# A convolution with sampled neighbours: its tap weights in 32x32 tiles, and three products in one bank

## The chip, the cores and the metric

The kernel runs on the 8 cores of one Trainium2 chip, as one program on all of them. Each core computes 64 of the 128 channels of one of the 4 images. The metric is the device time in microseconds of the slowest core, for the whole program. Three runs of the kernel before took 487.66, 488.85 and 489.08 us; the median is 488.85.

A core has five engines with a queue of instructions each: TensorE (PE in the profile, with its weight loads as PEld), VectorE (DVE), ScalarE (ACT), GpSimd (POOL) and SyncE (SP), which here only sends DMA requests. Each engine works through its queue in order; the kernel sets all waits between engines by hand, as semaphores.

## The reference

The input x has 4 images, 128 channels and 128 by 128 pixels, in float32. Two layers follow each other.

The first layer changes only the last 32x32 patch of each image. Up to four rounds of a small attention are computed on the patch, until a statistical test on projected values stops it.

The second layer is a bottleneck with a deformable 3x3 convolution:

```
y  = relu(group_norm(conv1x1(x, w1)))             # 128 -> 32 channels
off = conv3x3(y, w_off)                           # 18 planes: (dy, dx) for 9 taps
for tap (ky, kx):                                 # sample y between pixels
    py = row + ky + dy[tap];  px = column + kx + dx[tap]
    sampled[tap] = bilinear(y, py, px)            # zero outside the image
h  = einsum(sampled, w_def)  (+ y)                # 9 taps x 32 channels -> 32
out = relu(group_norm(conv1x1(h, w3)) + x)        # 32 -> 128 channels
```

The bilinear weights are made as triangles, max(0, 1 - |distance|), in each direction. All that is summed is float32, apart from the offsets, which pass through three bfloat16 parts.

## The kernel before

The program has three phases. Phase 1 streams x in, makes y and the patch. Phase 2, which the change is about, computes the second layer as long as no offset is larger than one pixel; a flag tells afterwards whether that held, and phase 3 is a general way for the case in which it did not.

Phase 2 cuts the 128 rows of the image into 8 chunks of 16 rows (`CHUNKS`). The 128 columns lie on the partitions as 4 strips of 28 columns and a rest of 16, each strip with the 32 channels or the 32 neighbouring columns on 32 partitions. So a tile of 512 columns holds the 16 x 28 main pixels and 4 x 16 pixels of the rest, for 4 strips at once.

For each chunk these things happen:

- **conv** (`fill`, lines 1025 to 1033): the 3x3 convolution for the offsets, on 96 partitions of `shifted`, into the bank `ps_side`. ScalarE copies it to `x36` (line 940), GpSimd cuts it into three bfloat16 parts (`cut`, lines 903 to 916), and SP places these parts (`place_cuts`) as `pxd` and `pyd`.
- **d and y** (`offsets`, lines 1039 to 1045): for each of the 9 taps, one matmul spreads the distance in x into the bank `ps_d`, one the offset in y into `ps_y`. ScalarE reads `ps_d` once (`distance`, line 956) and `ps_y` twice (`fall`, lines 961 and 962). VectorE and GpSimd make three weighted planes per tap from that (lines 1117, 901, 1133, 1127 and 1125).
- **sample** (`sample`, lines 1060 to 1083): three taps with the same ky are a set. A set has two steps, an even one for the blocks of pixels 0 and 1, an odd one for 2 and 3. Every matmul takes 32 rows and gives 32 rows: four strips are four row tiles, and the two blocks of a pair go to two different column tiles and to two banks of `ps_v`. ScalarE copies the result to `vs` (`keep`, line 968).
- **tap weights** (`add_taps`, lines 1047 to 1058): 128x128 matmuls with a matrix that holds the 32x32 tap weights four times, in the places that fit the strips, and zeros elsewhere. They add up over 9 taps in the bank `ps_sum`. VectorE adds y to that and leaves `sums` (`add_up`, line 1149).
- **h** (line 1036): two matmuls with w3 per chunk, into `ps_side`. ScalarE spreads each to its rows in `h_all` (lines 947 and 949), VectorE counts the statistics (`count`).

There are 48 steps, numbered n. The order of the work on PE is written out at lines 1085 to 1103. The uses of `ps_side` are put into steps by `CONV_STEP` and `H_STEP` (lines 75 and 76) through `uses(n)`; the tap weights of step n - 2 are done in step n; d and y run 4 to 6 taps ahead of the sample. ScalarE's order for a step (lines 991 to 1003) is: d and y of the first tap, keep the samples of the step before, empty `ps_side`, d and y of the second tap if there is one. SP's order is at lines 852 to 868.

## Time and profile before

| what | us |
|---|---|
| median of three runs | 488.85 |
| the profiled execution | 485.98 |
| its span on the slowest core | 484.4 |
| PE busy in the span | 378.9 |
| VectorE busy | 317.9 |
| ScalarE busy | 229.4 |
| GpSimd busy | 120.7 |

The profile shows one execution on the slowest core. Its own time is that of the execution, not of the median. "Busy" counts the time in which an engine executes something. A row of a group gives a line of the kernel, the engine, what is written and read, the shapes, the count, the busy time and the mean time of one instruction; matmuls overlap each other, so their count times their mean can be above their busy time. A float32 matmul is shown as two instructions. A row of a timeline gives the start in us from the start of the span, the time from the first start to the last end of the merged instructions, the engine, the line and the instruction; in brackets stand an idle time ahead of it and what ended that. Ends of matmuls are modelled, so I take times between two starts.

### The profile page before, as it was taken

To read this page: it belongs to the slowest core of one execution; us is meant where nothing else is said; L and a number is where in the kernel's file an instruction comes from. 1 tells how busy PE (TensorE), PEld (TensorE's weight loads), DVE (VectorE), ACT (ScalarE), POOL (GpSimd) and SP (SyncE) were. 2 spreads that over 40 slices of the span, in tenths; PEclk is the share of its full clock that TensorE was granted. 3 is DMA by queue.
4 is the path that set the end of the run, shared out by engine and by line. 5 is a ranking of instruction groups with operands and counts; after the bars stand their busy time and mean duration, and the time that the engine had idled before them with its cause. 6 is when DMAs were issued, how large, how long until landed. Compare 5 with 4: busy or idle time off the path is not lost.

```text
span 484.4 us, 18600 instructions; the slowest of 8 cores (478.2 to 484.4 us)
## 1 busy us (share of the span) xinstructions
PE 378.9 (78%) x8232; PEld 248.2 (51%) x8232; DVE 317.9 (66%) x588; ACT 229.4 (47%) x506; POOL 120.7 (25%) x128
## 2 busy tenths in 40 slices
PE   0865969696746238799999999999999999999300
PEld 0322535343312103578678677687687777878100
DVE  0224637374474728979779788797797897961281
ACT  1301304022202334556856856768568578672281
POOL 5000000501100013535244252272352542420000
PEclk9997979889785856999999999999999999999655
DMA  8996999989800581281802704406208021000056
GB/s 239 323 322 215 286 318 259 332 272 312 245 0 1 111 181 23 45 173 34 165 5 47 141 3 92 95 11 131 49 21 167 3 66 26 5 3 5 0 145 204
DMA packets 60917, 61.48 MB, mean 127 GB/s; under 512 B 34032, under 2 KB 49456, under 8 KB 60320
## 3 DMA queue, kind: packets, MB, share of 16 engines
q1 hardware_dynamic: 59792, 56.97, 45.0%
q0 software_dynamic: 464, 2.79, 1.7%
q8 instruction: 66, 1.08, 0.9%
q10 hardware_dynamic: 576, 0.48, 0.3%
q14 instruction: 19, 0.16, 0.1%
HBM read 51.33 MB, written 6.46 MB: 119 GB/s over the span
## 4 chain that ended last, share of the span: by engine, by line
PE 47%; DVE 5%; ACT 5%; SPq 3%; issue 3%; POOL 1%; DMA 1%; POOLq 0%; DVEq 0%; ACTq 0%
PE ps_v L1081 20%; PE ps_sum L1055 14%; PE ps_d L1043 3%; PE ps_side L1036 3%; PE ps_side L1027 3%; PE ps_y L1045 3%; SPq L849 2%; DVE h_all L1217 2%; ACT h_all L947 2%; SPq L855 1%; ACT away L956 1%; ACT ady L962 1%; ACT ydown L961 1%; DMA pxd<-cuts 1%; DVE xres L1163 1%
## 5 line engine op out<-in xcount | busy, mean ns | idle before, releaser
L1081 PE MATMUL ps_v<-planes,xT 32*32 32x252 f32 (+5 forms) x5376 | 122.4, 301 | 0.0
L901 POOL TENSOR_SCALAR hatp<-hat 128x512 f32<-128x512 f32 x72 | 67.8, 942 | 190.6 <-DVE hat L1117 184.1
L1081 PEld LDWEIGHTS ps_v<-planes,xT 32*32 32x32 f32 x5376 | 96.9, 104 | 32.3 <-issue 14.2
L1055 PEld LDWEIGHTS ps_sum<-vs,wbd 128*128 128x128 f32 x576 | 77.7, 190 | 7.4 <-ACT vs L968 0.8
L1055 PE MATMUL ps_sum<-vs,wbd 128*128 128x140 f32 (+2 forms) x576 | 78.0, 285 | 1.1 <-issue 0.6
L956 ACT ACTIVATE away<-ps_d 128x512 f32<-128x512 f32 x72 | 43.4, 603 | 69.1 <-PE ps_d L1043 68.9
L1117 DVE TENSOR_SCALAR hat<-away 128x512 f32<-128x512 f32 x72 | 41.2, 572 | 48.2 <-ACT away L956 48.1
L1133 DVE SCALAR_TENSOR_TENSOR planes<-ydown,hat 128x512 f32<-128x512 f32 x72 | 65.7, 912 | 0.7 <-ACT ady L962 0.6
L1127 DVE SCALAR_TENSOR_TENSOR planes<-ady,hat 128x512 f32<-128x512 f32 x72 | 55.3, 767 | 0.0
L1125 DVE SCALAR_TENSOR_TENSOR planes<-ydown,hatp 128x512 f32<-128x512 f32 x72 | 49.5, 687 | 0.5 <-POOL hatp L901 0.5
L968 ACT ACTIVATE vs<-ps_v 128x504 f32<-128x504 f32 (+1 forms) x96 | 42.7, 512 | 7.1 <-PE ps_v L1081 7.1
L961 ACT ACTIVATE ydown<-ps_y 128x512 f32<-128x512 f32 x72 | 42.9, 596 | 4.9 <-DVE planes L1125 4.5
L407 PE MATMUL ps_y<-xr,w_in 128*32 128x480 f32 x256 | 41.3, 681 | 4.2 <-issue 2.8
L962 ACT ACTIVATE ady<-ps_y 128x512 f32<-128x512 f32 x72 | 43.4, 603 | 0.0
L1043 PE MATMUL ps_d<-pxd,sel 128*128 128x512 bf16 x72 | 28.9, 401 | 15.1 <-DMA pxd<-cuts 13.4
L531 DVE BATCH_NORM_STATS2 y2stat<-ps_y 128x6 f32<-128x480 f32 x32 | 21.1, 660 | 20.2 <-PE ps_y L407 19.7
L1045 PE MATMUL ps_y<-pyd,sel 128*128 128x512 bf16 x72 | 28.5, 396 | 4.5 <-ACT ady L962 3.6
L947 ACT ACTIVATE h_all<-ps_side 64x224 f32<-64x224 f32 x64 | 22.5, 352 | 13.4 <-PE ps_side L1036 12.9
L426 PE MATMUL ps_k<-patch,proj 128*32 128x512 f32 x32 | 16.7, 650 | 14.1 <-DMA others<-in_patches 14.1
L319 POOL COPY shifted<-xres 32x2286 f32<-32x2286 f32 (+1 forms) x3 | 6.3, 2086 | 82.2 <-ACT xres L342 82.1
L342 ACT ACTIVATE xres<-ps_y 128x256 f32<-128x256 f32 x16 | 6.2, 385 | 42.3 <-PE ps_y L416 42.3
L1027 PE MATMUL ps_side<-shifted,w 96*32 96x448 f32 x192 | 23.6, 588 | 3.1 <-ACT shifted L976 3.1
(216 smaller groups left out, 436.6 us busy)
## 6 DMA issues: line engine op xcount, KB each, us to landing
xr<-in_x SPq DMA_DIRECT2D x16, 1920.0 KB, 14.3
shifted<-xd_padded SPq DMA_DIRECT2D x21, 320.0 KB, 5.1
xres<-in_xown SPq DMA_DIRECT2D x16, 256.0 KB, 4.1
out<-h_all SPq DMA_DIRECT2D x14, 256.0 KB, 4.1
xw<-xd_padded SPq DMA_DIRECT2D x28, 80.0 KB, 3.7
xd_padded<-xres SPq DMA_DIRECT2D x4, 520.0 KB, 7.3
others<-in_patches SPq DMA_DIRECT2D x1, 1536.0 KB, 12.4
h_all<-in_sel POOLq DMA_DIRECT2D x1, 1152.0 KB, 7.7
```

Of the source, the lines that this page charges most:

```text
L901: in_turn(nc.gpsimd.tensor_scalar(hatp[:, s % 2, :], hat[:, s % 2, :], -1.0, 1.0, ALU.mult, ALU.mult), hatp_ready, s + 1)
L956: nc.scalar.activation(away[:, s % 2, :], ps_d[:, :], ACT.Abs).then_inc(away_ready, 1)
L961: nc.scalar.activation(ydown[:, s % 2, :], ps_y[:, :], ACT.Copy)
L962: nc.scalar.activation(ady[:, s % 2, :], ps_y[:, :], ACT.Abs).then_inc(y_ready, 1)
L968: done = nc.scalar.activation(vs[:, V_AT[g]:V_AT[g + 1]], ps_v[:, g, 0:K * WIDTHS[g]], ACT.Copy)
L1043: nc.tensor.matmul(ps_d[:, :], sel2[:, 0, k, :], pxd[:, t % 2, :], start=True, stop=True).then_inc(d_filled, 1)
L1045: nc.tensor.matmul(ps_y[:, :], sel2[:, 1, k, :], pyd[:, t % 2, :], start=True, stop=True).then_inc(y_filled, 1)
L1055: mm = nc.tensor.matmul(ps_sum[:, SUM_AT[g]:SUM_AT[g + 1]], wbd[:, TURN[g], K * ky + kx, :], vs[:, V_AT[g] + kx * WIDTHS[g]:V_AT[g] + (kx ...
L1081: mm = nc.tensor.matmul(out[IC * quad:IC * quad + IC], xT[part, t % 2, at + r * WINDOW:at + (r + 1) * WINDOW], moving, start=(r == i0 + ky ...
L1125: nc.vector.scalar_tensor_tensor(target, ydown[:, s % 2, :], 0.0, hatp[:, s % 2, :], ALU.max, ALU.mult).then_inc(planes_ready, 1)
L1127: nc.vector.scalar_tensor_tensor(target, ady[:, s % 2, :], -1.0, hat[:, s % 2, :], ALU.add, ALU.mult)
L1133: nc.vector.scalar_tensor_tensor(target, ydown[:, s % 2, :], 0.0, hat[:, s % 2, :], ALU.min, ALU.mult)
```

## The change

The change does six things in phase 2.

1. The table of tap weights is 32 wide instead of four times 32 with zeros (`wtap` for `wbd`). `add_taps` does a whole set at once, as 24 matmuls of 32x32: for each kx and each row tile, one for the columns 0 to 231 and one for the columns 232 to 511. These two classes of columns have different column tiles and different banks: `ps_sum` has two banks now. The order of the columns changes for that: the 64 columns of the rest stand first.
2. The tap weights of a set are done 4 steps after its first step, in even steps alone.
3. For the second bank of `ps_sum`, `ps_side` is given up: conv and h go into the bank of d. So PE waits for ScalarE's read of d ahead of conv and h (`away_ready`), and for the emptying of conv and h ahead of d (`side_drained`).
4. The kept samples have two buffers of a whole set.
5. conv and h stand in other steps, all odd: conv of chunk t (from 2) in step 6 (t - 1) - 5, h of chunk t in steps 6 t + 9 and 6 t + 11. On VectorE the adding up stands one tap later and the statistics five taps later; the adding up has three instructions.
6. SP requests the rows for the next convolution ahead of placing the cuts.

```diff
-TURN = (0, 1, 0, 1)
+TURN = (0, 1, 1, 0)
+COLUMNS_AT = (64, 232, 372, 0)
+REGULAR_AT = GROUP * EDGE
+CLASSES = ((0, 232, 0), (232, BANK, 1))
...
-CONV_STEP = lambda t: max(0, 2 * K * (t - 1) - 2)
-H_STEP = 2 * K + 2
+CONV_STEP = lambda t: max(0, 2 * K * (t - 1) - 5)
+H_STEP = 2 * K + 3
...
-ADD_AT = TAPS + 5
+ADD_AT = TAPS + 6
+COUNT_AT = 5
...
-        vs = sb("vs", [C, K * BANK])
+        vs = sb("vs", [C, 2, K, BANK])
...
-        ps_sum = ctx.enter_context(nc.psum_tensor("ps_sum", [C, BANK], F32))
+        ps_sum = ctx.enter_context(nc.psum_tensor("ps_sum", [C, len(CLASSES), BANK], F32))
...
-        ps_side = ctx.enter_context(nc.psum_tensor("ps_side", [C, BANK], F32))
+        ps_side = ps_d
...
-                if (n - H_STEP - b) % (2 * K) == 0 and n >= H_STEP + b:
-                    found += [(("h", b), (n - H_STEP - b) // (2 * K))]
+                if (n - H_STEP - 2 * b) % (2 * K) == 0 and n >= H_STEP + 2 * b:
+                    found += [(("h", b), (n - H_STEP - 2 * b) // (2 * K))]
...
                 for t in range(LAST):
+                    if t + 2 <= LAST:
+                        load_shifted(t + 2)
                     place_cuts(t + 1)
                     if t + 2 <= LAST:
-                        load_shifted(t + 2)
                         load_strips(t + 2)
...
-                    at_least(act, taps_added, n - 1)
+                    at_least(act, taps_added, n // 2 - 1)
...
                 def fill(use):
                     (kind, n), t = use
                     at_least(pe, side_drained, NUMBER[use] - 1)
+                    at_least(pe, away_ready, placed["d"])
+                    placed["side"] = NUMBER[use]
...
                     at_least(pe, away_ready, s)
+                    at_least(pe, side_drained, placed["side"])
+                    placed["d"] = s + 1
...
-                    for g in PAIRS[pair]:
-                        for kx in range(K):
-                            mm = nc.tensor.matmul(ps_sum[:, SUM_AT[g]:SUM_AT[g + 1]], wbd[:, TURN[g], K * ky + kx, :],
-                                                  vs[:, V_AT[g] + kx * WIDTHS[g]:V_AT[g] + (kx + 1) * WIDTHS[g]],
-                                                  start=(ky == 0 and kx == 0 and g == 0), stop=False, skip_group_check=True)
+                    for kx in range(K):
+                        for r in range(4):
+                            for c, (lo, hi, turn) in enumerate(CLASSES):
+                                part, quad = slice(IC * r, IC * r + IC), (r - turn) % 4
+                                mm = nc.tensor.matmul(ps_sum[IC * quad:IC * quad + IC, c, lo:hi], wtap[part, K * ky + kx, :], vs[part, u % 2, kx, lo:hi],
+                                                      start=(ky == 0 and kx == 0), stop=False, skip_group_check=True)
...
-                    if n >= 2:
-                        add_taps(n - 2)
+                    if n % 2 == 0 and n >= 4:
+                        add_taps((n - 4) // 2)
```

On PE before, around the first h of a chunk, an even step reads so: d and y, the tap weights of the step before last, h into `ps_side`, d and y of the next tap, and the sample.

```order
L1043 MATMUL ps_d<-pxd,sel 128x512
L1045 MATMUL ps_y<-pyd,sel 128x512
L1055 MATMUL ps_sum<-vs,wbd 128x168 x3
L1055 MATMUL ps_sum<-vs,wbd 128x140 x3
L1036 MATMUL ps_side<-sums,w3r 128x512
L1043 MATMUL ps_d<-pxd,sel 128x512
L1045 MATMUL ps_y<-pyd,sel 128x512
L1081 MATMUL ps_v<-planes,xT 32x3x28 x8
```

The sample goes on behind the last row; the bank of h is not written again before the second h, in the step that follows.

With the change the first h of a chunk stands in an odd step, behind the end of the even step's sample. Its product is named after the bank, `ps_d`.

```order
L1091 MATMUL ps_v<-planes,xT 32x3x28 x8
L1053 MATMUL ps_d<-pxd,sel 128x512
L1055 MATMUL ps_y<-pyd,sel 128x512
L1044 MATMUL ps_d<-sums,w3r 128x512
L1091 MATMUL ps_v<-planes,xT 32x3x28 x4
L1091 MATMUL ps_v<-planes,xT 32x3x16 x4
```

d and h, which write the same bank, now stand one instruction apart, and the sample follows h.

The tap weights of the change end an even step's first half; these are the last two of the 24 matmuls and what follows.

```order
L1066 MATMUL ps_sum<-vs,wtap 32x232
L1066 MATMUL ps_sum<-vs,wtap 32x280
L1053 MATMUL ps_d<-pxd,sel 128x512
L1055 MATMUL ps_y<-pyd,sel 128x512
L1091 MATMUL ps_v<-planes,xT 32x3x28 x8
L1091 MATMUL ps_v<-planes,xT 32x3x56 x8
```

So small tiles, 128x128 tiles and small tiles follow each other within an even step, where before d, y and the tap weights were all 128x128.

On SP before, the queue in one chunk after the loads of x for the residual (`xres`) is: placing the cuts, the rows for the next convolution, the strips.

```order
L867 DMA xres<-in_xown 64x1024 x2
L849 DMA pxd<-cuts 27x1x512 x4
L849 DMA pyd<-cuts 27x1x512 x4
L827 DMA shifted<-xd_padded 32x20x128 x3
L838 DMA xw<-xd_padded 32x20x32
```

Now the rows come first.

```order
L870 DMA xres<-in_xown 64x1024 x2
L829 DMA shifted<-xd_padded 32x20x128 x3
L851 DMA pxd<-cuts 27x1x512 x4
L851 DMA pyd<-cuts 27x1x512 x4
L840 DMA xw<-xd_padded 32x20x32
```

The three requests no longer stand behind the wait for the cuts; they wait for the convolution of the chunk before alone.

## Rows read from the trace of the kernel before

**Rows 1.** Group of the page: line, operation, names, shapes, count | busy, mean | idle

```profile
L1081 PE MATMUL ps_v<-planes,xT 32*32 32x252 f32 (+5 forms) x5376 | 122.4, 301 | 0.0
```

**Rows 2.** Windows: stretch, length, busy PE, PEld, DVE, ACT, POOL, clock, DMA, GB/s

```profile
310.00:342.00 32.00, 31.85 (x810) 23.60 (x809) 27.61 (x42) 21.77 (x51) 13.38 (x13) 1.00 0.39 86
```

**Rows 3.** Chain of waits: start, length, what; one row a chunk

```profile
332.43 0.87 PE ps_side L1036 x2
...
365.46 0.87 PE ps_side L1036 x2
```

**Rows 4.** Timeline of PE in the steady part: start, length, what

```profile
332.27 1.02 PE L1036 MATMUL ps_side<-sums,w3r 128*128 128x512 f32 x2
333.13 0.38 PE L1043 MATMUL ps_d<-pxd,sel 128*128 128x512 bf16 x1
...
336.89 0.39 PE L1045 MATMUL ps_y<-pyd,sel 128*128 128x512 bf16 x1
...
343.82 0.96 PE L1027 MATMUL ps_side<-shifted,w 96*32 96x448 f32 x8
...
346.55 0.39 PE L1043 MATMUL ps_d<-pxd,sel 128*128 128x512 bf16 x1
...
347.09 2.76 PE L1081 MATMUL ps_v<-planes,xT 32*32 32x84 f32 x120
349.79 0.39 PE L1043 MATMUL ps_d<-pxd,sel 128*128 128x512 bf16 x1
...
350.23 1.49 PE L1055 MATMUL ps_sum<-vs,wbd 128*128 128x140 f32 x12
351.65 2.34 PE L1081 MATMUL ps_v<-planes,xT 32*32 32x84 f32 x104
353.92 0.39 PE L1043 MATMUL ps_d<-pxd,sel 128*128 128x512 bf16 x1
...
355.93 0.38 PE L1043 MATMUL ps_d<-pxd,sel 128*128 128x512 bf16 x1
```

**Rows 5.** Timeline of ACT in the steady part

```profile
328.00 1.02 ACT L968 ACTIVATE vs<-ps_v 128x504 f32<-128x504 f32 x2
...
333.33 0.71 ACT L947 ACTIVATE h_all<-ps_side 64x224 f32<-64x224 f32 x2 [0.43 <-PE ps_side L1036]
...
335.01 0.22 ACT L949 ACTIVATE h_all<-ps_side 64x64 f32<-64x64 f32 x1
...
336.23 0.60 ACT L962 ACTIVATE ady<-ps_y 128x512 f32<-128x512 f32 x1
...
354.35 0.60 ACT L956 ACTIVATE away<-ps_d 128x512 f32<-128x512 f32 x1 [1.66 <-PE ps_d L1043]
...
355.80 0.76 ACT L968 ACTIVATE vs<-ps_v 128x420 f32<-128x420 f32 x2
```

**Rows 6.** Timeline of PE at the start of phase 2

```profile
190.08 0.39 PE L1043 MATMUL ps_d<-pxd,sel 128*128 128x512 bf16 x1
...
204.62 0.39 PE L1043 MATMUL ps_d<-pxd,sel 128*128 128x512 bf16 x1 [1.32 <-DMA pyd<-cuts]
...
213.59 0.39 PE L1043 MATMUL ps_d<-pxd,sel 128*128 128x512 bf16 x1
```

**Rows 7.** DMA issues of the page: names, queue, count, KB each, us to landing

```profile
shifted<-xd_padded SPq DMA_DIRECT2D x21, 320.0 KB, 5.1
```

**Rows 8.** Timeline of POOL in phase 1, behind its table loads

```profile
130.94 2.10 POOL L324 CAST sel<-h_all 128x2304 bf16<-128x2304 f32 x1 [11.42 <-DMA wbd<-in_wbd]
```

**Rows 9.** Groups of VectorE's adding up, shapes kept apart

```profile
L1149 DVE TENSOR_TENSOR sums<-ps_sum,xw 128x448 f32<-128x448 f32 x8 | 4.9, 613 | 10.6 <-PE ps_sum L1055 10.6
...
L1151 DVE TENSOR_TENSOR sums<-ps_sum,xw 128x64 f32<-128x64 f32 x8 | 1.7, 209 | 0.0
```

**Rows 10.** Timeline of DVE: the last plane of two taps in a row

```profile
358.76 0.68 DVE L1125 SCALAR_TENSOR_TENSOR planes<-ydown,hatp 128x512 f32<-128x512 f32 x1
...
361.31 0.68 DVE L1125 SCALAR_TENSOR_TENSOR planes<-ydown,hatp 128x512 f32<-128x512 f32 x1
```

More of the change, by code:

```diff
@@ L791, in uses @@
             for b in range(2):
-                if (n - H_STEP - b) % (2 * K) == 0 and n >= H_STEP + b:
-                    found += [(("h", b), (n - H_STEP - b) // (2 * K))]
+                if (n - H_STEP - 2 * b) % (2 * K) == 0 and n >= H_STEP + 2 * b:
+                    found += [(("h", b), (n - H_STEP - 2 * b) // (2 * K))]
             return found
         FIRST_USES = [(("conv", 0), 0)]
-        LAST_USES = [use for n in range(STEPS, STEPS + 2 * K) for use in uses(n) if use[0][0] == "h" and use[1] <= LAST]
+        LAST_USES = [use for n in range(STEPS, STEPS + 2 * K + 6) for use in uses(n) if use[0][0] == "h" and use[1] <= LAST]
         USES = FIRST_USES + [use for n in range(STEPS) for use in uses(n)] + LAST_USES
@@ L1015, in _ @@
             def _(pe):
+                placed = {"d": 0, "side": 0}
                 def fill(use):
@@ L1148, in add_up @@
                     rows = xw[:, t % XW_SETS, :].rearrange("p (r j) -> p r j", j=WINDOW)
[L1149 to L1152 removed]
+                    nc.vector.tensor_tensor(sums[:, 0:REGULAR_AT].rearrange("p (r x) -> p r x", x=EDGE), ps_sum[:, 0, 0:REGULAR_AT].rearrange("p (r x) -> p r x", x=EDGE),
+                                            rows[:, ZROWS + HALO:ZROWS + HALO + GROUP, W - EDGE - EDGE_FROM:WINDOW - HALO], ALU.add)
+                    for c, (lo, hi, turn) in enumerate(CLASSES):
+                        lo = max(lo, REGULAR_AT)
+                        first, after = (lo - REGULAR_AT) // STRIDE, (hi - REGULAR_AT) // STRIDE
+                        done = nc.vector.tensor_tensor(sums[:, lo:hi].rearrange("p (r x) -> p r x", x=STRIDE), ps_sum[:, c, lo:hi].rearrange("p (r x) -> p r x", x=STRIDE),
+                                                       rows[:, HALO + first:HALO + after, HALO:HALO + STRIDE], ALU.add)
+                    done.then_inc(sums_ready, 1)
                 def count(t, b):
@@ L1191, in _ @@
                         add_up(t - 1)
-                    if k == 0 and t >= 2:
+                    if k == COUNT_AT and t >= 2:
                         count(t - 2, 0)
@@ L1554, in layout @@
     w36[..., 0:2 * TAPS] = woff.transpose(4, 2, 3, 1, 0).reshape(K, IC, K, 2 * TAPS)
-    wbd = np.zeros((4, IC, 2, TAPS, 4, IC), np.float32)
-    for q in range(4):
-        for n in range(2):
-            wbd[(q + n) % 4, :, n, :, q] = i["L1_conv_w_def"].reshape(IC, IC, TAPS).transpose(1, 2, 0)
+    wtap = np.tile(i["L1_conv_w_def"].reshape(IC, IC, TAPS).transpose(1, 2, 0), (4, 1, 1))
     quarters = np.arange(PIX).reshape(QUARTERS, QROWS // STEP_ROWS, STEP_ROWS, W)
```

37 lines of the change are left out of this document (16 added, 21 removed).

## Prediction

> **What bounds the kernel now.** I read the page's groups of instructions first, then busy time by stretches, the chain of waits, and last the timelines of single engines over one chunk. Phase 2 is the only phase that the change touches, but for one table load. In it TensorE is the bound: in 32 us of the steady part it is busy 31.85, VectorE 27.61, ScalarE 21.77, at granted clock 1.00, the higher level of 2.4 GHz [rows 2]. In the chain of waits the same piece, the matmul for h, comes back after 33.03 us, chunk by chunk [rows 3]; I call that the period. The PE timeline shows what fills it [rows 4]. One set of three taps, without convolution or h, runs from 346.55 to 355.93, 9.38 us: d and y with the switch to small tiles 0.54, first sample 2.70, d and y 0.44, tap weights of one pair 1.42 (switch included), second sample 2.27, d and y 0.44, tap weights of the other pair 1.57. Three sets are 28.14; the convolution adds 2.73 (343.82 to 346.55), the two h 0.86 each (332.27 to 333.13). That makes 32.59; the 0.44 that is left are short waits for ScalarE beside the h matmuls. So whatever shortens PE's own work shortens the period, until another wait ends last.
>
> **Tap weights.** Before, a set cost 1.42 + 1.57 = 2.99 us of 128x128 matmuls. Now it is 24 small ones: for each kx, four row tiles times two column tiles, 232 and 280 columns wide. How long they take is read from the sample, which has the same arrangement: two column tiles, two banks, four row tiles. There the longer column tile has 6 x 9 x 28 = 1512 columns in 2.70 us, and 5 x 9 x 28 = 1260 in 2.27, 1.79 and 1.80 ns a column, with the other column tile hidden beside it. That tiles really run side by side is seen in the group's row: 5376 matmuls of 301 ns mean are 1618 us of work in 122.4 us of busy time [rows 1]. The longer tile now has 3 x 280 = 840 columns: 840 x 1.80 = 1.51 us. Bounds: 1.50 from below; from above 3 x 512 x 1.80 = 2.76, where the two column tiles take turns. I take 1.51, since the nearest row is of the same form. The switch to small tiles (0.54 against 0.44 for d and y) is now paid three times a set instead of twice, the one beside the second sample having stood in the 1.42. A set becomes 0.54 + 1.51 + 0.54 + 2.70 + 0.54 + 2.27 = 8.10 us, 1.28 less. From the fifth sample on (214.1 us) before still has 22.5 sets of tap weights to do and the change 23, so this is 22.5 x 1.28 - 0.8 = 28.0 us less.
>
> **One bank for d, convolution and h.** All these uses now stand in odd steps, behind d and y and ahead of the second sample. Two waits are new.
> First, the use must wait until ScalarE has read d. With d at 0, ScalarE starts at 0.43 (353.92 to 354.35), reads 0.60 us, and PE goes on 0.06 after that (the read of 336.23 ends at 336.83, PE starts at 336.89): 1.09 [rows 4, 5]. y is through at 0.44, so PE stands for 0.65 us. Behind the waiting use stand the sample and all of PE.
> Second, the next d must wait until ScalarE has emptied the bank. An h matmul runs 1.09 to 1.95, the sample with its switch to 4.32. ScalarE meanwhile reads d and y (1.45 from the start of one to the next kind of work, 354.35 to 355.80), keeps the pair of samples (1.02), and only then empties h, 333.33 to 335.23, 1.90 us: 0.43 + 1.45 + 1.02 + 1.90 + 0.06 = 4.86 [rows 5]. PE waits 0.54 more. For a convolution the emptying is one 0.60 us read under a sample of 2.27 and costs nothing.
> So a convolution costs 0.65 more and an h 0.65 + 0.54 = 1.19 more. There are 5 convolutions after the start and 12 h with a d beside them (the last steps have no d left): 3.3 + 14.3 = 17.6 us. Bounds: nothing, if other waits cover them, and twice as much, if ScalarE is late by another such piece. The 0.44 us of waits beside the old places of h go, 7 x 0.44 = 3.1.
>
> **Start.** The second convolution moves from step 4 to step 1, before its rows are there. The first one ends at 190.08 [rows 6]; only then may its rows be overwritten. A request for rows lands 5.1 after it goes out [rows 7], 195.2 for the first of three; I take 196.3 for the last. Convolution to 199.0, second sample to 201.4; d there, the next d when that one is read, 202.5, its y when the reads of y are done, 203.5, the third sample with its switch from 203.8 to 206.5. There stands the first d of the next chunk; before it waited until 204.62 for its own data, so most of the delay lies under a wait that is there anyway. From there before needs 9.5 us to the fifth sample (213.59 and 0.54), with two pairs of tap weights and a convolution; the change needs 0.54 + 2.27 + 0.44 + 0.10 + 1.51 + 0.54 = 5.4, which is 211.9. That is 2.2 us less; between 0 and 4, by when the rows land.
>
> **Costed at nothing.** The request for rows that is moved ahead of the cuts: three issues on SP's queue ahead of eight, at a time when SP waits for the cuts. Two buffers for the kept samples: ScalarE did not wait for the old one. The tap table shrinks from 1152 to 144 KB: GpSimd waited for it until 130.94 [rows 8], phase 1 goes on behind that, and the first d, which needs the result, waits for the cuts, not for it; so nothing to gain but some 2 us if the last input slices, loaded at the same time, land sooner. The adding up is three VectorE instructions instead of two; a small one costs 0.21 us, of which I take 0.15 as the price of a third [rows 9]; it counts only at the very end, elsewhere VectorE has time in hand.
>
> **Sum.** -28.0 + 17.6 - 3.1 - 2.2 + 0.15 = -15.6 us. The profiled execution took 485.98 us (span 484.4 and 1.6 around it), so 470.4. The median of the three runs is 488.85, 2.9 above it; I carry that over: 473.
>
> **Rule against it.** In the sample four row tiles write one bank at once, each its own 32 partitions, and 1512 columns a tile take 2.70 us; in turn they would take four times that [rows 4]. The Trainium skill, TensorEngine Tiling (Array Packing), section Restrictions and Gotchas, says the opposite: "Different row tiles cannot access same PSUM bank simultaneously". By that rule the new tap weights, four row tiles in one bank, would take turns; the trace does not agree with it for these tiles.
>
> **Rivals.**
> 1. The new waits are mostly covered, and VectorE becomes the bound. For: with 27.61 of 32 us it needs 28.5 in a period of 33.03 [rows 2], and the change's PE work without the two waits is 3 x 8.10 + 2.73 + 1.72 = 28.8. Against: ScalarE's queue is strictly in the order of the walk above. Period about 29.1 instead of 31.8, six times: 473 - 16 = 457.
> 2. Slower by ScalarE's queue. In the step of the first h, ScalarE must overwrite the older y copy, for which VectorE has to be through with the tap two earlier; behind that read stand the kept samples, the emptying of h, and by the shared bank PE's next d. VectorE adds up only when the tap weights of the chunk before are done, now one step later. After those it needs 0.61 + 0.21 + 0.15 = 0.97 for the adding up and 2.55 for a tap [rows 9, 10], 3.5 with nothing between; ScalarE wants it 0.54 + 2.70 + 0.43 + 0.60 = 4.3 us after the same point: 0.8 us in hand, less what passes between engines. If that is lost and every h waits a tap more, 12 x 2.55 = 30.6: 504. It decides from 1.3 us more per h.
> 3. The waits are twice what I take, through the matmul's and the read's latencies: 17.6 more: about 490, no change.
> 4. The two column tiles take turns because they stream from the same row tile at once: 2.76 instead of 1.51, 23 x 1.25 = 28.8 more: 502. Against it stands the sample.
> 5. The four row tiles of a bank take turns: 4 x 840 x 1.80 = 6.0 us a set, 4.5 more, 104 us: 577. The rule quoted above is this one; the sample's rows speak plainly against it.
>
> **How the numbers follow.** Forecast 0.66, rival 1 0.12, rival 2 0.10, rival 3 0.07, rival 4 0.04, rival 5 0.01. About 0.3% is what a measurement of this kernel can tell from no change: 487.4 to 490.3. Faster is the forecast and rival 1, 0.78; no change 0.07; slower rivals 2, 4 and 5, 0.15. The forecast's own range is 464 to 482: 0.15 us on a wait of which there are 29 gives 4, 0.15 on 23 sets 3.5, the start 2. To leave out no more than 2 in 10 the range reaches towards rival 1 and half way to the no-change case: 460 to 485.
>
> **What would show it.** In the profile after: the tap weights' PE time from 24 x 2.99 = 72 us to about 36; a period of about 31.8 in the chain; PE idle ahead of the convolution and h for ScalarE's read of d, 0.65 each, and ahead of d for the emptying of h, 0.5; VectorE's wait for d shorter than before, with a new wait of it for the tap weights before the adding up; the rows of the second convolution awaited near 196. I am wrong if a set's tap weights take over 2 us, if PE hardly waits for ScalarE (rival 1), or if ScalarE waits for VectorE ahead of its copies of y (rival 2).

## The result, and the profile after

The changed kernel takes 494.72 us in the median of ten runs, the kernel before, measured beside it, 489.08. The ratio is 1.013, with a 95% interval of 1.0084 to 1.0176: slower by 1.3%, where 473 was forecast. The page of the profile after, of a core with a span of 493.3 us, has these rows (busy time; DMA queues: packets, MB, share; then the chain of waits by engine; the group of the new tap weights; and a DMA issue):

```profile
PE 359.9 (73%) x8808; PEld 201.2 (41%) x8808; DVE 311.6 (63%) x596; ACT 228.1 (46%) x506; POOL 117.3 (24%) x128
...
q8 instruction: 70, 1.15, 1.0%
...
PE 45%; issue 7%; ACT 6%; DVE 5%; SPq 2%; DMA 2%; ACTq 0%; DVEq 0%
...
L1066 PE MATMUL ps_sum<-vs,wtap 32*32 32x280 f32 (+1 forms) x1152 | 42.7, 378 | 1.6 <-issue 1.5
...
shifted<-xd_padded SPq DMA_DIRECT2D x21, 320.0 KB, 6.5
```

The page before has these:

```profile
q8 instruction: 66, 1.08, 0.9%
...
PE 47%; DVE 5%; ACT 5%; SPq 3%; issue 3%; POOL 1%; DMA 1%; POOLq 0%; DVEq 0%; ACTq 0%
...
L1055 PE MATMUL ps_sum<-vs,wbd 128*128 128x140 f32 (+2 forms) x576 | 78.0, 285 | 1.1 <-issue 0.6
```

TensorE has less to do, 359.9 us against 378.9, and the tap weights fell from 78.0 to 42.7 us. Yet the span grew by 9 us. The odd item is "issue": 7% of the chain instead of 3%, some 34 us, in which an engine waited for nothing that the profile shows. The PE timeline of one step tells where. It is of core 7, which has a span of 493.4 us, as are the rows behind it (start, length, what, and in brackets the idle time ahead and what ended it):

```profile
321.25 1.65 PE L1066 MATMUL ps_sum<-vs,wtap 32*32 32x232 f32 x48
322.83 0.39 PE L1053 MATMUL ps_d<-pxd,sel 128*128 128x512 bf16 x1
323.06 0.38 PE L1055 MATMUL ps_y<-pyd,sel 128*128 128x512 bf16 x1
323.37 2.76 PE L1091 MATMUL ps_v<-planes,xT 32*32 32x84 f32 x120
326.06 0.39 PE L1053 MATMUL ps_d<-pxd,sel 128*128 128x512 bf16 x1
326.29 0.38 PE L1055 MATMUL ps_y<-pyd,sel 128*128 128x512 bf16 x1
329.26 1.10 PE L1044 MATMUL ps_d<-sums,w3r 128*128 128x512 f32 x2 [2.59 <-issue]
...
365.07 4.25 PE L1091 MATMUL ps_v<-planes,xT 32*32 32x84 f32 x104
```

Up to 326.29 this is the forecast walk, as [rows 4] gave it: the tap weights take 321.25 to 322.83, 1.58 us. Then PE stands for 2.59 us. I call that a stand. On this core there are six between 205 and 365 us, of 1.45 to 3.13 us, 15.6 together; every core has about one a chunk, of 2.3 to 4.1 us, and none over 1 us after 400 us. They come at different places in the order of the work: inside the tap weights, inside a sample, between d and y, ahead of h. The kernel before has none over 1 us in that part, bar the wait of [rows 6].

The windows of the same core around two stands (columns as in [rows 2]):

```profile
315.90:326.70 10.80, 9.93 (x290) 5.87 (x282) 9.59 (x15) 8.08 (x20) 3.99 (x5) 1.00 0.92 172
326.70:329.30 2.60, 0.04 (x1) 0.07 (x1) 2.60 (x4) 2.26 (x5) 2.08 (x3) 1.00 0.06 11
329.30:349.40 20.10, 19.58 (x605) 12.38 (x606) 14.93 (x27) 12.07 (x28) 7.38 (x8) 1.00 0.10 20
...
360.30:363.10 2.80, 0.04 (x1) 0.04 (x1) 2.80 (x4) 2.24 (x5) 2.31 (x2) 0.83 0.08 14
363.10:371.00 7.90, 7.90 (x153) 4.41 (x156) 2.52 (x5) 2.95 (x9) 2.80 (x4) 0.63 0.11 20
```

Two things stand there. Ahead of the stand the DMA engines are busy for 92% of 10.8 us: xres of the chunk (2 x 256 KB) and, now right behind it, the shifted rows (3 x 320 KB). And the second stand is followed by 7.9 us at a mean clock of 0.63, much of it at the lower of the two levels, 1.2 GHz and not 2.4: the sample at 365.07 takes 4.25 us instead of 2.34.

The packets of instructions are the third row to read. Of q8, which carries them, the stretch from 319.35 to 326.40 has no packet, the one behind it two (rows of the two stretches; the share counts a packet where it starts, so it can pass 100%):

```profile
q1 hardware_dynamic: 2097, 1.45, 102.9%
issues: line engine op xcount, KB each, median us to landing
shifted<-xd_padded SPq DMA_DIRECT2D x3, 320.0 KB, 6.1
...
q1 hardware_dynamic: 163, 0.08, 6.1%
q8 instruction: 2, 0.03, 2.4%
```

q8 is TensorE's supply: on the pages it has 66 packets with 12 matmuls a set and 70 with 24. 1.15 MB in 70 packets are 16.4 KB each. On this core most intervals between two of them are 3.6 to 5.5 us, and here it is 7.1 (319.30 to 326.44). PE goes on 2.8 us after the late packet has started. The four other stands over 2.6 us look alike: intervals of 6.9 to 7.5 us, PE back 2.6 to 2.9 after the packet.

What PE stands for comes out when TensorE's instructions are counted through the trace. The first one behind these five stands is number 4795, 6843, 8635, 10427 and 12219, and these numbers differ by multiples of 256. So a packet holds a piece of 256 instructions, and PE stands at the end of one piece until the next has come. A packet starts only after PE has begun the piece ahead of it: 0.1 to 1.6 us after between 220 and 400 us, but 4.2 to 4.7 us after at these five, where PE has work for 4.2 to 4.4 us. The late packets take no longer themselves, 1.2 to 1.4 us against 0.9 to 1.4 for the others; it is their start that is late. The kernel before has long intervals, too, up to 8.7 us under its own transfers. There its packets start at most 3.7 us after the piece ahead, and PE doesn't stand over 1.0 us.

### The profile page after: what moved, and what is told of

It reads as the page before. It is cut to its first block, busy times and chain, and to the rows that moved or that the text cites. A ratio compares the mean times of both kernels' runs of the same rounds, so it can differ in the third digit from the quotient of the medians.

```text
span 493.3 us, 19760 instructions; the slowest of 8 cores (479.9 to 493.4 us)
## 1 busy us (share of the span) xinstructions
PE 359.9 (73%) x8808; PEld 201.2 (41%) x8808; DVE 311.6 (63%) x596; ACT 228.1 (46%) x506; POOL 117.3 (24%) x128
## 3 DMA queue, kind: packets, MB, share of 16 engines
q8 instruction: 70, 1.15, 1.0%
## 4 chain that ended last, share of the span: by engine, by line
PE 45%; issue 7%; ACT 6%; DVE 5%; SPq 2%; DMA 2%; ACTq 0%; DVEq 0%
PE ps_v L1091 22%; PE ps_sum L1066 8%; PE ps_d L1053 4%; PE ps_d L1035 4%; PE ps_y L1055 3%; PE ps_d L1044 3%; DVE h_all L1232 2%; ACT h_all L950 2%; DMA shifted<-xd_padded 1%; SPq L851 1%; ACT vs L971 1%; SPq L857 1%; ACT ydown L964 1%; ACT ady L965 1%; ACT h_all L952 1%
## 5 line engine op out<-in xcount | busy, mean ns | idle before, releaser
L1091 PE MATMUL ps_v<-planes,xT 32*32 32x252 f32 (+5 forms) x5376 | 130.6, 310 | 5.6 <-issue 5.5
L1091 PEld LDWEIGHTS ps_v<-planes,xT 32*32 32x32 f32 x5376 | 100.5, 107 | 51.4 <-issue 33.0
L904 POOL TENSOR_SCALAR hatp<-hat 128x512 f32<-128x512 f32 x72 | 66.0, 917 | 210.3 <-DVE hat L1128 182.6
L1128 DVE TENSOR_SCALAR hat<-away 128x512 f32<-128x512 f32 x72 | 35.6, 494 | 62.4 <-ACT away L959 61.4
L964 ACT ACTIVATE ydown<-ps_y 128x512 f32<-128x512 f32 x72 | 42.7, 593 | 9.6 <-PE ps_y L1055 7.3
L971 ACT ACTIVATE vs<-ps_v 128x504 f32<-128x504 f32 (+1 forms) x96 | 42.7, 512 | 6.5 <-PE ps_v L1091 6.5
L1066 PE MATMUL ps_sum<-vs,wtap 32*32 32x280 f32 (+1 forms) x1152 | 42.7, 378 | 1.6 <-issue 1.5
L411 PE MATMUL ps_y<-xr,w_in 128*32 128x480 f32 x256 | 39.1, 642 | 5.1 <-issue 3.7
L1066 PEld LDWEIGHTS ps_sum<-vs,wtap 32*32 32x32 f32 x1152 | 26.3, 104 | 14.9 <-issue 12.9
L1044 PE MATMUL ps_d<-sums,w3r 128*128 128x512 f32 x32 | 21.0, 743 | 13.2 <-issue 10.2
L1035 PE MATMUL ps_d<-shifted,w 96*32 96x448 f32 x192 | 23.5, 583 | 8.1 <-ACT shifted L980 3.1
L950 ACT ACTIVATE h_all<-ps_d 64x224 f32<-64x224 f32 x64 | 22.6, 353 | 12.0 <-PE ps_d L1044 11.4
```

Of the source, the lines that this page charges most:

```text
L904: in_turn(nc.gpsimd.tensor_scalar(hatp[:, s % 2, :], hat[:, s % 2, :], -1.0, 1.0, ALU.mult, ALU.mult), hatp_ready, s + 1)
L964: nc.scalar.activation(ydown[:, s % 2, :], ps_y[:, :], ACT.Copy)
L971: done = nc.scalar.activation(vs[:, n // 2 % 2, :, COLUMNS_AT[g]:COLUMNS_AT[g] + WIDTHS[g]], ps_v[:, g, 0:K * WIDTHS[g]].rearrange("p (k w ...
L1035: mm = nc.tensor.matmul(bank[WINDOW * q:WINDOW * q + WINDOW, 0:MAIN], w36[:, ky, :], shifted[:, HALO - 1 + ky:HALO - 1 + ky + ROWS, STRIDE ...
L1066: mm = nc.tensor.matmul(ps_sum[IC * quad:IC * quad + IC, c, lo:hi], wtap[part, K * ky + kx, :], vs[part, u % 2, kx, lo:hi], start=(ky == 0 ...
L1091: mm = nc.tensor.matmul(out[IC * quad:IC * quad + IC], xT[part, t % 2, at + r * WINDOW:at + (r + 1) * WINDOW], moving, start=(r == i0 + ky ...
```

## The experiments

**Theory A:** TensorE runs out of instructions, since their packets come late while xres and the rows requested ahead are transferred in one burst. **B:** the new tap weights use up instructions too fast, burst or not: 24 matmuls a set, not 12. **C:** the shared bank costs more than the walk said.

### Taking the burst apart

In the first, the loads of xres go out behind the loop over the chunks.

```diff
-                    for n in ((t, LAST) if t == 0 else (t,)):
-                        for h in range(2):
-                            sp.dma_start(xres[OWN * h:...
+                for n in range(CHUNKS):
+                    for h in range(2):
+                        sp.dma_start(xres[OWN * h:...
```

> The changed kernel, with the sixteen loads of xres (256 KB each, needed only at the very end) moved on SyncE behind the loop over the chunks. The changed kernel shows one stand of TensorE of 2.4 to 4.1 us per chunk that ends in 'issue', on every core, while xres and shifted rows land back to back; a packet of instructions lands late each time. Theory A (TensorE's instructions come late because the transfers of xres and of the rows requested ahead run in one burst): the stands between 200 and 400 us go, or shrink under 1 us, the period falls from about 35 to about 32.3 us, and the time is 475 to 480 us; stands may turn up after 400 us, where the loads now go. Theory B (twice as many matmuls in the tap weights use up instructions faster than they come, whatever else is transferred): the stands stay, 493 to 496 us. Theory C (the shared bank of d, conv and h is what costs): no change either, 493 to 496 us.

Measured: 484.9 us, ratio 0.988 (0.981 to 0.995). The stands over 2.1 us are gone from the chunks. They sit where the loads now go: every core has one of 1.9 to 4.7 us between 399 and 409 us. So the time is 5 us above what A expected. PE timeline of one core:

```profile
396.34 1.07 PE L1091 MATMUL ps_v<-planes,xT 32*32 32x84 f32 x44
402.03 1.51 PE L1091 MATMUL ps_v<-planes,xT 32*32 32x252 f32 x24 [4.62 <-issue]
```

In the second they stand between the cuts and the strips.

```diff
                     place_cuts(t + 1)
-                    if t + 2 <= LAST:
-                        load_strips(t + 2)
                     for n in ((t, LAST) if t == 0 else (t,)):
...
+                    if t + 2 <= LAST:
+                        load_strips(t + 2)
```

> The changed kernel, with each chunk's two loads of xres put between the placing of the cuts and the strips, so that they go out about 14 us ahead of the shifted rows and no longer right in front of them. Theory A (one burst of xres and shifted rows holds up the instructions): each of the two bursts is now half as long; the stands fall under 1.5 us or go, 475 to 483 us. Theory B (denser instructions alone): stands as before, 493 to 496 us. Theory C (shared bank): 493 to 496 us.

Measured: 481.05 us, 0.983 (0.975 to 0.990); on another chip, where 480 to 483 was expected, 480.55, 0.989 (0.983 to 0.995). The least disturbed core has chunk after chunk as in this window:

```profile
266.40:297.90 31.50, 29.65 (x891) 18.26 (x887) 27.68 (x44) 22.27 (x52) 13.41 (x14) 1.00 0.38 74
```

So some 12 to 15 us of the changed kernel, by the ratios of the two chips, are the order of two requests. That is theory A. It is against C, for the period, the time from one h to the same h of the next chunk, is 31.5 us here with the bank shared, and the walk said 31.8.

In the third the kernel before gets the new order.

```diff
+                    if t + 2 <= LAST:
+                        load_shifted(t + 2)
                     place_cuts(t + 1)
                     if t + 2 <= LAST:
-                        load_shifted(t + 2)
                         load_strips(t + 2)
```

> The kernel before, with one edit alone: on SyncE the shifted rows are requested ahead of the placing of the cuts, as in the changed kernel. Theory A (the burst is enough): TensorE gets stands of 2 to 4 us in five or six chunks, 498 to 508 us. Theory B (the denser instructions of the tap weights are needed): no stands over 1.3 us, within 2 us of before, 487 to 491 us. Theory C (shared bank): no change, 487 to 491 us.

Measured: 493.12 us, 1.007 (1.003 to 1.011), stands of at most 1.5 us. The order alone costs the old kernel a quarter of what it costs the new one: A needs something of B.

In the fourth the changed kernel's tap weights stand in larger tiles.

```diff
-CLASSES = ((0, 232, 0), (232, BANK, 1))
+CLASSES = ((0, 232, 0), (232, BANK, 2))
...
-                        for r in range(4):
+                        for r in range(2):
...
-                                part, quad = slice(IC * r, IC * r + IC), (r - turn) % 4
+                                part, pair = slice(2 * IC * r, 2 * IC * r + 2 * IC), (2 * r - turn) % 4
```

> The changed kernel with the tap weights in tiles of 64x64 (two copies of the 32x32 weights on the diagonal) instead of 32x32: 12 matmuls a set as in the kernel before, not 24, over the same columns (840 in each of four tiles side by side), transfers and their order untouched. The tap weights should again take about 1.6 us a set. Theory A (burst alone): the stands of 2.4 to 4.1 us stay, 490 to 495 us. Theory B (density of instructions): about 216 matmuls and weight loads fewer per chunk, as in the kernel before; the stands go, 473 to 479 us. Theory C (shared bank): 493 to 496 us.

Measured: 484.01 us (481.48 to 487.17) beside 489.61, in the burst of the changed kernel. The tap weights take the same 1.58 us a set in half the instructions: 144 matmuls and weight loads fewer a chunk, not the 216 expected. Stands of up to 3.4 us are left in some chunks, most are 1 to 2. PE's waits from 225 to 386 us of one of its slower cores (what waited for what: sum, times, longest):

```profile
PE ps_d L1044 <- issue: 5.3, 10, 0.6
PE ps_v L1091 <- issue: 4.4, 3, 2.7
```

The 32x32 form could still be the cause, so the 64x64 tiles were cut in two by columns: again 24 matmuls a set, as many instructions as in the changed kernel.

```diff
+                                for at, to in ((lo, (lo + hi) // 2), ((lo + hi) // 2, hi)):
-                                    ... ps_sum[..., c, lo:hi] ... vs[part, u % 2, kx, lo:hi]
+                                    ... ps_sum[..., c, at:to] ... vs[part, u % 2, kx, at:to]
```

> The kernel with tiles of 64x64 and the burst of the changed kernel (484.0 us), with the columns of each of its 12 matmuls a set cut in two (116 and 116, 140 and 140): 24 matmuls a set, 1,173,440 bytes of instructions for TensorE as in the changed kernel, the same columns in all. If it is the number of instructions under the burst: stands of 2.4 to 4 us in most chunks again, 490 to 497 us. If it is the 32x32 form (four row tiles that write to one bank, say): stands of 0 to 2.7 us as in 64x64, 483 to 487 us.

Measured: 491.38 us, 1.010 (1.001 to 1.020), stands of 2 to 3.6 us in nearly every chunk again; the same list for its slowest core:

```profile
PE ps_d L1044 <- issue: 8.5, 7, 3.3
PE ps_y L1055 <- issue: 5.6, 2, 2.9
```

Summed over a core from 205 to 390 us, the stands of 1 us and more are 4.6 us with 64x64 tiles, 13.8 with the halves and 15.7 in the changed kernel (medians of the eight cores). It is the number of instructions, not the form of the tiles. Two kernels change the dose of the transfers from chunk to chunk, the changed one and the kernel before with its rows ahead.

```diff
-                    for n in ((t, LAST) if t == 0 else (t,)):
+                    for n in {0: (0, LAST), 2: (1, 2), 4: (3, 4), 6: (5, 6)}.get(t, ()):
```

> The changed kernel with the loads of xres in every second chunk, twice as many at a time (chunks 0 and 7 in the first, 1 and 2 in the third, 3 and 4 in the fifth, 5 and 6 at the end), in their place right ahead of the shifted rows. Theory A (the burst of transfers holds up TensorE's instructions): stands of 4 us or more in the third and fifth chunk (about 285 to 300 and 355 to 370 us), none over 1.5 us in the second and fourth. Theory B (denser instructions alone): a stand of 2.4 to 4.1 us in every chunk as in the changed kernel. If the stands come from somewhere in the program (a place in the instructions, a wait no row shows): the same, one in every chunk.

Measured once: 491.58 us. Stands of 1.4 to 4.3 us in the third chunk on seven of eight cores, of 1.9 to 4.0 in the fifth on seven; in the second on three cores (1.2 to 2.1), in the fourth on two (1.8 and 2.3). So the longest stands follow the dose; that none over 1.5 us would come in the second and fourth chunk missed on three cores. PE timeline of one core, third chunk:

```profile
283.83 0.39 PE L1053 MATMUL ps_d<-pxd,sel 128*128 128x512 bf16 x1
287.90 0.38 PE L1055 MATMUL ps_y<-pyd,sel 128*128 128x512 bf16 x1 [3.68 <-issue]
```

> The kernel before with the shifted rows ahead of the cuts (493.1 us, stands of at most 1.5 us) and xres loaded two chunks at a time in every second chunk, right in front of the shifted rows, as tried on the changed kernel, where the stands then came in the third and fifth chunk alone (2 to 4.3 us). If the length of the burst is enough, stands of 2 us or more in the third and fifth chunk here too. If it takes the changed kernel's more numerous instructions as well: none over 1.5 us.

Measured once: 494.19 us. No stand over 1.8 us: a longer burst is not enough either.

Last, both edits that had helped, the order and the 64x64 tiles, in one kernel.

> Both edits together that had each taken the time below the kernel before: xres between cuts and strips (481.05 us), and tap weights in 64x64 tiles (484.01 us). If both act on the same thing, TensorE's late instructions, they don't add: after the first edit only stands of 1.2 to 2.5 us in the first chunk are left, so 478.5 to 481 us. If the 64x64 tiles gave their 10.7 us in another way (fewer matmuls to start, or a quicker sum), it adds: 470 to 474 us.

Measured: 485.06 us, 0.989 (0.984 to 0.993), on a chip where the kernel before took 492.63. The two edits don't add, as is expected if they act on the same thing. The table puts it together, as ratios to the kernel before and, behind the semicolon, the sum of the stands of 1 us and more from 205 to 390 us (median of the cores):

| tap weights | xres and rows in one burst | apart |
|---|---|---|
| as before, 12 matmuls a set | 1.007; 1.3 us | 1 (the kernel before); 0 |
| 64x64, 12 | 0.989 (484.01 to 489.61, no interval); 4.6 | 0.989; 3.3 |
| 64x64 in halves, 24 | 1.010; 13.8 | |
| 32x32, 24 (the change) | 1.013; 15.7 | 0.983, 0.989; 3.3, 3.0 |

The number of instructions sets the pace, and it sets one thing more. A chunk has 1791 of TensorE's instructions with 24 matmuls a set, seven pieces of 256, so a piece ends at the same place of every chunk. With 12 it has 1647, 6.4 pieces; the kernel before with its rows ahead has its stands only at the instructions 6843 and 10171, two chunks apart. How much of the loss is the pace and how much is this meeting of a piece's end with the burst, no run separates.

A direct attempt to add instructions without matmuls failed: 110 waits on something long over, ahead of each conv and h.

```diff
+                    for _ in range(110 if t else 0):
+                        pe.wait_ge(side_drained, 1)
                     at_least(pe, away_ready, placed["d"])
```

> The kernel with tiles of 64x64 (484.0 us, burst as in the changed kernel), with 110 waits on something long over put ahead of each convolution and h from chunk 1 on. They do nothing but take up TensorE's instruction bytes: two waits are one instruction, 55 a place, three places a chunk, and bring the bytes for TensorE from 1,099,712 to 1,173,632; the changed kernel has 1,173,440, the kernel before 1,099,584. They stand where TensorE waits for the emptying of a bank anyway. Theory A with density (what runs dry is TensorE's supply of instructions): the stands come back to 2.4 to 4 us in most chunks and the time to 491 to 497 us. Rival (the 32x32 matmuls themselves make the stands, by their number or form): stands of 0 to 2.7 us as with 64x64, 484 to 488 us; the padding itself costs at most a microsecond a chunk where it isn't hidden.

Measured: 616.48 us, 1.262. The waits alone took 5.3 to 5.6 us a place, about 50 ns each, so the program no longer used up its instructions faster. It says nothing on A; but it has the 70 packets of q8 again with the 12 matmuls a set of the 64x64 tiles, so q8 does carry TensorE's program.

### The start

```diff
-CONV_STEP = lambda t: max(0, 2 * K * (t - 1) - 5)
+CONV_STEP = lambda t: 3 if t == 2 else max(0, 2 * K * (t - 1) - 5)
...
-                    for n in ((t, LAST) if t == 0 else (t,)):
+                    for n in ((t, LAST) if t == LAST - 1 else (t,)):
```

> The previous kernel with two edits at the start: the convolution of chunk 2 at step 3 instead of step 1, so that its shifted rows, which only leave when the convolution of chunk 1 has run, have time to land; and the load of xres for the last chunk moved from the first burst to the last. The changed kernel shows 2.1 to 3.7 us of TensorE waiting before that convolution and a stand in the first chunk. Theory that both are on the path: 3 to 6 us faster than the run beside it, 473 to 477 us. Rival, that the sampling points (DVE and ScalarE) set the pace at the start and the wait is filled anyway: within 1 us of the run beside it.

> The changed kernel (tiles of 32x32) with three moves: xres between cuts and strips, the convolution of chunk 2 at step 3 instead of 1, xres of the last chunk in the last burst. In the runs so far xres behind the cuts gave a time 0.983 of before, and the two moves at the start brought chunk 0 from 34 to 36 us back to 28.7. If those 4 to 6 us are on the path and the tiles of 64x64 add nothing, this is 475 to 478 us and 3 to 6 us below the run with xres moved alone; if the pace at the start is set by other engines, it equals that run (481).

Measured: with 64x64 tiles 481.87 us, 0.983 (0.974 to 0.991), 3.2 below the run beside it. On another chip 479.00 with 32x32 and 478.57 with 64x64, beside 480.55 without the moves: 1.5 to 2 us, less than expected. That 32x32 and 64x64 are 0.4 us apart is what was expected if 64x64 gains through late instructions alone. The wait for the rows is gone (chunk 0 takes 28 to 32 us instead of 31 to 36), though with 32x32 every core has a stand for instructions of 1.3 to 3.0 us in its place, between 189 and 197 us. From the first d to the last the median core, of the six with full records, takes 246 us instead of 249; on the slowest core, which sets the time, less of it is left.

### The shared bank

```diff
# the kernel before, with
+        ps_side = ps_d
+ (the steps of conv and h, their waits, the later adding up, and SP's order as in "own rows after cuts")
```

> The kernel before with one part of the change alone: convolution and h in the bank of d, at the steps of the changed kernel, and (as these steps need) the rows requested ahead of the cuts, with xres behind the cuts so that no burst forms. The tap weights stay as before, 2.99 us a set. By the prediction's walk the sharing adds about 17.6 us in the loop over chunks (waits of d for conv and h and back, in full, since TensorE is busy over 97% there): 502 to 508 us. Theory C (the sharing costs more than the walk says): 510 us or more. Rival (the waits are hidden, since samples and tap weights that wait for other engines move up): 489 to 494 us.

Measured: 518.98 us, 1.059 (1.043 to 1.076); an undisturbed chunk takes 35.2 us, 2.2 more than before. The time lies where the expectation had put theory C, 510 or more. Yet the run shows neither C nor the walk's price, as the PE timeline tells:

```profile
312.83 1.81 PE L1063 MATMUL ps_sum<-vs,wbd 128*128 128x168 f32 x12 [2.29 <-DVE sums L1160]
...
317.92 0.38 PE L1053 MATMUL ps_y<-pyd,sel 128*128 128x512 bf16 x1
318.14 1.49 PE L1063 MATMUL ps_sum<-vs,wbd 128*128 128x140 f32 x12
319.47 1.08 PE L1042 MATMUL ps_d<-sums,w3r 128*128 128x512 f32 x2
```

The old tap weights stand between d and h here, so h waits for nothing. The 2.2 us are another wait: the tap weights of the next chunk for VectorE's adding up. Behind that wait the granted clock fell to 0.50 in about half of the chunks, and these take 36.8 us. That gave an idea: put the new tap weights there, in the kernel with the start mended.

```diff
-                    if n % 2 == 0 and n >= 4:
-                        add_taps((n - 4) // 2)
+                    if n % 2 == 1 and n >= 3:
+                        add_taps((n - 3) // 2)
...
-ADD_AT = TAPS + 6
+ADD_AT = TAPS + 4
```

> The kernel with xres behind the cuts and the start mended (479.0 us), with the tap weights of a set three steps after its first step, in odd steps, so that they stand between d and the convolution or h; the adding up two taps earlier on VectorE. If the shared bank's waits are what the walk says (0.65 us of PE at each of three uses a chunk, and 0.3 to 0.5 at each of two emptyings), they lie beside the 1.6 us of tap weights now: the period falls by 2.5 to 3 us from 31.5 to 28.6 to 29, where VectorE (27.4 us busy a chunk) is near to the bound, and the time to 458 to 466 us. If TensorE's instructions, now used up still faster, come late again under the transfers: stands of 1 to 3 us, 466 to 478 us. If the waits weren't on the path: 477 to 481 us.

> The same with the tap weights in 64x64 tiles (12 matmuls a set instead of 24, 478.6 us without the new place). If instructions come late again in the 32x32 kernel beside it, this one has fewer stands and is 2 to 8 us faster than that; if not, both are the same within 2 us, 458 to 466 us.

Measured: 501.64 us, 1.026 (1.020 to 1.032), and with 64x64 496.76, 1.017 (1.011 to 1.023). My expectation missed. PE timeline of one core:

```profile
300.06 0.38 PE L1055 MATMUL ps_y<-pyd,sel 128*128 128x512 bf16 x1
300.95 0.38 PE L1053 MATMUL ps_d<-pxd,sel 128*128 128x512 bf16 x1 [0.52 <-issue]
301.89 0.39 PE L1055 MATMUL ps_y<-pyd,sel 128*128 128x512 bf16 x1 [0.56 <-ACT ady L965]
...
317.79 1.64 PE L1066 MATMUL ps_sum<-vs,wtap 32*32 32x232 f32 x48
319.37 1.12 PE L1044 MATMUL ps_d<-sums,w3r 128*128 128x512 f32 x2
```

The wait ahead of h is gone, as the walk has it. But the tap weights had stood between the two d of the even step, and there 0.52 + 0.56 us of waits opened, three times a chunk: 3.2 lost for 1.5 won. With 64x64 the period is 33.2 instead of 31.5, just these 1.7. A bank that is filled four times a set, three d and a conv or h, needs four pieces of other work between; a set has three. So a sample was cut, in the kernel with the start mended and 64x64 tiles.

```diff
# emptying first (ScalarE, a step)
+                    for use in uses(n):
+                        drain(use)
                     if n:
                         keep(n - 1)
-                    for use in uses(n):
-                        drain(use)
# use inside sample (PE, besides)
+                        if i == 4:
+                            for use in between:
+                                fill(use)
```

> The kernel with the start mended and tiles of 64x64 (478.6 us, the period 31.5), with one edit on ScalarE: the bank is emptied of conv or h ahead of keeping the samples of the step before, not behind. By the walk h is then empty 1.02 us earlier, at 3.9 us after d, before the sample ends at 4.4, so that the wait of the next d behind h (0.3 to 0.5 us, twice a chunk) goes: the period 30.8, 3 to 6 us faster, 473 to 476 us. Rival, that the kept samples, now up to 1.9 us later, hold up the tap weights or the next sample: 479 us or more.

> The previous kernel, with conv and h of odd steps put behind the first 16 matmuls of the sample instead of ahead of it, so that some 0.7 us of sample lie beside ScalarE's read of d; two more switches of tile size of 0.1 us each. By the walk each of three uses a chunk gains 0.65 - 0.2 = 0.45 us: the period about 29.5, 465 to 471 us. Rival, that the h then comes no earlier and the next d waits for its emptying instead: no gain for h, 0.45 for conv alone, 471 to 474 us. Rival, instructions late again or VectorE (27.4 us a chunk) the bound: 472 us or more.

Measured: 476.09 us, 0.976 (0.971 to 0.981), the period 31.0; and 471.17 us, 0.968 (0.964 to 0.972), the period 30.2 (PE timeline and window of one core):

```profile
264.97 0.63 PE L1094 MATMUL ps_v<-planes,xT 32*32 32x84 f32 x32
265.55 1.10 PE L1044 MATMUL ps_d<-sums,w3r 128*128 128x512 f32 x2
266.58 1.91 PE L1094 MATMUL ps_v<-planes,xT 32*32 32x252 f32 x72
268.74 0.38 PE L1053 MATMUL ps_d<-pxd,sel 128*128 128x512 bf16 x1 [0.25 <-ACT h_all L952]
...
264.40:294.70 30.30, 30.05 (x823) 18.35 (x816) 27.89 (x44) 22.64 (x52) 13.44 (x14) 1.00 0.38 76
```

h follows the first 32 instructions of the sample with no wait. PE is busy 30.05 of 30.30 us. Both gains are a little smaller than expected, and stands of up to 2.9 us are left on some cores. This version is 3.2% faster than the kernel before.

## Why the prediction was wrong, step by step

**Tap weights:** right. 1.51 us a set was forecast, 1.58 measured, the same with 64x64. The trace goes on disagreeing with the rule weighed there (the Trainium skill, TensorEngine Tiling (Array Packing), section Restrictions and Gotchas): four row tiles write one bank at once.

**One bank:** right in mechanism, somewhat too high. Ahead of conv and h PE stands 0.5 instead of 0.65 us, and the profile puts that down to "issue", too; behind h 0.3 instead of 0.54. Taking most of both away brought 7.4 us (478.57 to 471.17; as ratios to the kernel before beside each, 0.983 to 0.968), less than the 17.6 of the whole term, as switches and part of the waits remain.

**Period:** 31.8 forecast, 31.5 measured where nothing disturbs it, in the runs with the burst apart; 33.03 before [rows 3]. In the changed kernel itself h came back after 33.4 to 36.7 us. None of the rivals 1 to 5 came about. That rival 3's 490 lies nearest to the 494.72 is luck: the waits were smaller than forecast, not twice as long.

**Start:** the rows of conv 2 were awaited as forecast, 3.63 us up to 196.59, conv till 201.84; I had 196.3 and 199.0. The conv ran at the lower clock (0.50 granted from 194.9 to 201.7), 5.25 us instead of 2.73, which I didn't have:

```profile
196.59 1.72 PE L1035 MATMUL ps_d<-shifted,w 96*32 96x448 f32 x8 [3.63 <-DMA shifted<-xd_padded]
...
201.84 2.34 PE L1091 MATMUL ps_v<-planes,xT 32*32 32x84 f32 x104
```

**Costed at nothing:** the step that failed. "The request for rows that is moved ahead of the cuts" was counted as three issues on SP's queue. What I left out is what it then runs beside: it follows xres at once, 1.5 MB in one burst, and in this burst the instructions come late. The stands are 15.6 us on core 7, and taking the burst apart brought 12 to 15. The tap weights belong to it: I counted their columns, not their instructions. In the undisturbed stretch from 329.30 PE takes 605 + 606 matmuls and weight loads in 20.1 us, 60 a us; before it was 810 + 809 in 32, 51 a us [rows 2]. So a piece of 256 lasts less long, 4.2 to 4.4 us ahead of the stands against 4.8 to 5.1 in the kernel before with its rows ahead, and its packets start later, 3.8 to 5.4 us against up to 3.9. Both lengthen the stand.

**Sum:** on core 7 the part from the first d to the last took 266.9 us; 255.9 before, less 15.6, would be 240.3. Of the 26.6 too much, 15.6 are the stands, less some 3.4, as four of them cover the 0.52 us ahead of h and the 0.32 behind it that come otherwise. Some 12 are the lower clock. That is an estimate from the windows at a granted clock of 0.50, of whose busy time half is taken as lost: PE was busy 5.1 us there in conv 2, and behind four of the stands 6.4, 3.4, 3.1 and 5.9. The kernel before has no such window from 190 to 430 us on any core. The last 2 us I did not place. With the burst apart and the start mended, the least disturbed core takes 241.6 for that part. The slowest cores of that kernel still have stands of 1.0 to 2.3 us behind the start, and the time is that of the slowest core: 479, not 473.

**Left open:** why a packet starts late in a burst. The rows show that it starts late, that its own transfer is no longer, and that PE stands for it; what its start waits for, none shows.

## What to carry to other kernels

Where an engine works through thousands of small instructions, count them per microsecond as one counts columns: their supply shares the DMA engines with the data, and a denser program can turn a harmless burst into a stand. Here a stand cost again through the lower clock behind it. When a request moves, look at which transfers it lands beside, not only at the queue it stands in. And when two uses share a bank, count the turns of the bank against the pieces of work that can lie between them; work that is moved to cover one wait may have covered another.

## What the runs showed of the hardware that was not expected

- TensorE's instructions arrive in packets of 16 KB, 256 instructions each. In all runs but the padded one, every stand of 1 us or more from 205 to 430 us that ends in "issue" lies at the end of such a piece (278 of 278 on the cores with full records), and PE goes on 2.3 to 3.3 us after a packet's start. The Trainium skill (Runtime: NRT & Kernel Launch, section Instruction fetch mechanics) has them refilled in 16 KiB blocks of 256 instructions, which the trace bears out, and calls the cost of a block's end "mostly hidden"; that holds for the kernel before, while here a late block cost 2.3 to 4.1 us.
- "issue" as a releaser means two things here: 0.5 us ahead of h is the wait for ScalarE's read (in the run with xres behind the cuts some of these waits have ScalarE's line 959 as releaser, at the same 0.5), 2 us and more is missing instructions. The q8 packets tell them apart.
- A wait on TensorE that is already over costs about 50 ns: 110 of them took 5.3 to 5.6 us.
- A stand of 2.81 us was followed by 7.9 us at a mean clock of 0.63; behind one of 2.59 us the clock stayed at 1.00. In the old tap weights with the shared bank the clock fell behind about half of the waits of 2.29 us.
